# Loading expert numbers into TensorE's registers four slots ahead

**Trace summary.** How to read it: one execution, slowest core, us unless ns; L and a number is a source line. 1 busy time by engine, 2 the same in 40 slices (tenths; PEclk the granted TensorE clock), 3 DMA queues, 4 the chain that set the end, 5 groups by cost and what they waited for, 6 DMA issues and landing times.

```text
span 518.0 us, 9869 instructions
## 1 busy us (share of the span) xinstructions
PE 433.3 (84%) x2805; PEld 388.1 (75%) x2805; DVE 310.4 (60%) x879; ACT 272.5 (53%) x658; POOL 223.4 (43%) x244
## 2 busy tenths in 40 slices
PE   1879969784598359996999999966999999999994
PEld 1546524383598149995999999965999999999993
DVE  6999848876844767552755555532555555555552
ACT  2669879082223146663666666632454555555551
POOL 2245100000574057777777644450444444444443
PEclk9989979976555669997999999996999999999999
DMA  7744000000111325313555421115532332331000
GB/s 213 212 121 123 22 1 0 0 0 1 32 56 55 77 77 141 91 54 116 158 158 152 128 71 69 52 39 167 167 90 80 94 96 85 89 90 45 27 30 21
DMA packets 38478, 42.71 MB, mean 82 GB/s; under 512 B 6879, under 2 KB 31502, under 8 KB 38432
## 3 DMA queue, kind: packets, MB, share of 16 engines
q1 hardware_dynamic: 30704, 24.92, 18.6%
q0 software_dynamic: 7728, 17.19, 9.7%
HBM read 23.08 MB, written 20.39 MB: 84 GB/s over the span
## 4 chain that ended last, share of the span: by engine, by line
PE 78%; DVE 12%; issue 4%; ACT 2%; DMA 2%; POOL 2%; SPq 0%; POOLq 0%; ACTq 0%; DVEq 0%
PE ps L866 26%; PE ps L881 17%; PE ps L873 8%; PE ps L764 5%; PE ps L779 5%; PE ps L811 4%; PE ps L852 4%; PE ps L796 2%; PE ps L805 2%; PE ps L756 2%; PE ps L785 1%; DVE st L507 1%; DMA list<-big 1%; DMA big<-list 1%; PE ps L822 1%
## 5 line engine op out<-in xcount | busy, mean ns | idle before, releaser
L718 DVE TENSOR_TENSOR big<-ps,big 128x341 f32<-128x341 f32 x142 | 73.0, 514 | 114.3 <-ACT big L416 113.9
L866 PE MATMUL ps<-w13s,zTh 128*128 x568 | 127.8, 348 | 0.0
L881 PE MATMUL ps<-w2s,hTs 114*128 (+1 forms) x852 | 119.1, 276 | 0.2
L416 ACT ACTIVATE big<-ps 128x341 f32<-128x341 f32 x142 | 64.8, 457 | 95.7 <-PE ps L866 94.3
L294 POOL DMA_INDIRECT list<-rows,place x64 | 61.8, 965 | 119.6 <-DVE rows L647 100.7
L307 POOL DMA_INDIRECT out_rows<-big x71 | 69.7, 982 | 95.6 <-DVE big L724 89.0
L881 PEld LDWEIGHTS ps<-w2s,hTs 114*128 114x128 f32 (+1 forms) x852 | 106.8, 192 | 0.6 <-issue 0.6
L866 PEld LDWEIGHTS ps<-w13s,zTh 128*128 128x128 f32 x568 | 90.8, 196 | 0.2
L301 POOL DMA_INDIRECT list<-big x71 | 70.5, 993 | 42.2 <-DVE big L724 28.0
L873 PE MATMUL ps<-ident,big 128*114 128x128 f32 x426 | 70.1, 273 | 0.2
L420 ACT ACTIVATE hTs<-ps 114x384 f32<-114x384 f32 x142 | 68.9, 485 | 1.8 <-PE ps L873 1.8
(11 more groups left out here) (143 smaller groups left out, 468.2 us busy)
## 6 DMA issues: line engine op xcount, KB each, us to landing
big<-list SPq DMA_DIRECT2D x71, 131.0 KB, 2.1
big<-list SPq DMA_DIRECT2D x71, 67.0 KB, 2.1
st<-w_t SPq DMA_DIRECT2D x8, 341.0 KB, 6.5
list<-blank SPq DMA_DIRECT2D x9, 131.0 KB
list<-big POOLq DMA_INDIRECT x71, 2.6
out_rows<-big POOLq DMA_INDIRECT x71, 2.3
list<-rows,place POOLq DMA_INDIRECT x64, 2.3
w2s<-w_t SPq DMA_DIRECT2D x8, 114.0 KB
```

The source lines that it names most:

```text
L416: S.activation(sil[:, g % 2, :], ps13[g % 2][:, 0:HF], ACT.Silu).then_inc(silu_ok, 1)
L718: V.tensor_tensor(hsl[:, g % 2, 0:HF], ps13[g % 2][:, HF:2 * HF], sil[:, g % 2, :], ALU.mult).then_inc(h_ok, 1)
L866: ins = mm(o, z[:, b, :], w13_at(e, part, c0, n), start=st, stop=sp_)
L881: ins = mm(psy[g % 2], hTs[0:k, g % 2, j * P:(j + 1) * P], w2_at(e, j, k), start=(j == 0), stop=(j == 2))
```

**Timings so far.**

| | before |
|---|---|
| median of 3 runs (lowest to highest) | 519.02 us (518.95 to 519.58) |
| profiled execution, its own time | 519.78 us |
| span of the profiled execution | 518.0 us |
| TensorE matmul busy | 433.3 us (84%) |
| TensorE weight load busy | 388.1 us (75%) |
| VectorE busy | 310.4 us (60%) |
| ScalarE busy | 272.5 us (53%) |
| GpSimd busy | 223.4 us (43%) |
| share of TensorE in the chain that ended last | 78% |
| share of "issue" in that chain | 4% |

**Computes.**

```python
x = x + _L0_gnn_ref(_layernorm(x, axis=-1), adj, ...)
x = x + _L0_ffn_ref(_layernorm(x, axis=-1), router_w, w1, w2, w3)
# inside _L0_ffn_ref, with flat = x.reshape(-1, C):
probs = jax.nn.softmax(flat @ router_w.T, axis=-1)
topk_probs, topk_idx = jax.lax.top_k(probs, TOP_K)
...
h1 = jnp.einsum('nc,ehc->neh', flat, w1)
h3 = jnp.einsum('nc,ehc->neh', flat, w3)
h = jax.nn.silu(h1) * h3
y = jnp.einsum('neh,ech->nec', h, w2)
out = jnp.einsum('ne,nec->nc', gates, y)
```

**Patch.** Before each pass the first eight expert numbers are loaded. The next eight are loaded in the middle of a batch, between h13 and hT of its fifth slot, four slots ahead of their first use. A load may now run across a border of two stages, and waits for the part of the table that holds its last entry. Loads that began at a border (slots 17 and 37) are gone; the dictionary of registers is no longer emptied between the passes.

```diff
+            ex = {}
+
+            def fetch(n0, n1):
+
+                if n1 > n0:
+                    last = sum(n1 - 1 >= n for n in DUE[:-1]) + 1 if n1 <= FIRST else STAGES + 1
+                    pe.wait_ge(tabled, last)
+                    ex.update(zip(range(n0, n1), experts(n0, n1)))
+
             for a, b in ((0, FIRST), (FIRST, NI)):
-                ex = {}
+                fetch(a, a + BATCH)
                 for g in range(a, b + 2):
-                    if g in [a, *DUE] or (g < b and (g - a) % BATCH == 0):
-                        s = sum(g >= n for n in DUE[:-1])
-                        pe.wait_ge(tabled, s + 1 if g < FIRST else STAGES + 1)
-                        ends = [n for n in (*DUE, NI) if n > g][0]
-                        n1 = min(ends, g + BATCH - (g - a) % BATCH)
-                        if g < b:
-                            ex.update(zip(range(g, n1), experts(g, n1)))
                     if g == a:
                         zT(a)
                     if g + 1 < b:
                         zT(g + 1)
                     if g < b:
                         h13(g, ex[g])
+                    if (g - a) % BATCH == BATCH // 2:
+                        fetch(g + BATCH // 2, min(g + BATCH // 2 + BATCH, b))
                     if a < g <= b:
                         hT(g - 1)
                     if g >= a + 2:
```

**Forecast.** From about 194 us on, TensorE was taken to bound the kernel, with 5.4 us idle in 8 waits at loads. Of that 3 to 5.4 us would go, giving 515.4 us, 8 times in 10 between 513.0 and 518.4.

**After the run.** The kernel now needs 0.6% less time.

The changed kernel takes 515.67 us (median of 4 runs, 514.8 to 516.77) beside 518.99 us for the kernel before (median of 4, 517.9 to 519.58). The ratio is 0.994, with a 95% interval of 0.9914 to 0.9965: 3.3 us faster.

A forecast was written before the change was run, and what follows sets the result against it.

The forecast's parts named there:

- Being four slots early is worth nothing in itself: Loads on TensorE: if a load holds up all that follows, only the work queued ahead of it counts.
- The load would start 0.52 us after the last result of VectorE: Load behind h13: 0.52 us after L714's end at 405.08, so it starts near 405.6 us.
- some 1.8 us of work would cover it: Load behind h13: about 1.8 us of queued work covers a load of 1.97 us, against about 1.5 before.
- 0.3 us or less would stay of each gap: TensorE's gaps at loads in the second pass: 0.3 us or less stays of each 0.67 us.
- an end of h13 near 407.4 us: Followed slot without a gap: zT starts near 406.38, h13 ends near 407.4, from their 0.28 and about 1 us.
- 3 to 5.4 us go from the path of the end: Second pass: of 5.4 us idle in 8 waits ahead of zT, 3 to 5.4 us goes.
- A load might take 0.6 us at the new place: Loads behind h13: where the first pass's 0.6 us returns, all the idle time goes.
- The strongest way to the other side: Load latency grows with queued work; gaps return behind h13, 0.2 us longer on 8 loads: 520.6 us; slower by over 0.2%: 0.07.
- The two short loads at the stage borders: Register loads: the change removes these two of 20 loads and moves the rest behind h13.
- All the idle time lies in the second pass: TensorE's waits at loads: 5.4 us in 8 waits, all in the second pass; the first pass's loads cost nothing.

**Why the prediction was right, and where it was off.**

The forecast was 515.4 us, between 513.0 and 518.4; measured were 515.67 us.

The main cause: a load of eight expert numbers holds up TensorE's instruction stream for its whole length, about 2 us in the second pass, and the change put it where more work is queued ahead of it. At the head of a slot 1.48 us of a load were covered and a gap of 0.67 us stayed; behind h13 it was 1.77 us, with a gap of 0.31. In the second pass the idle time in such gaps went from 5.4 to 2.5 us, and the pass itself from 164.2 to 160.7 us.

- *Being four slots early is worth nothing in itself.* It held. With the loads four slots early but at the head of the slot, the gaps summed to 5.3 us and the second pass took 164.5 us, as before; with the loads behind h13 but only one slot early it took 161.2 us, nearly the whole gain. The place in the stream did it, not the distance.
- *The load would start 0.52 us after the last result of VectorE that TensorE's stream waits for ahead of it, some 1.8 us of work would cover it, and 0.3 us or less would stay of each gap.* In the gap that was followed it started 0.6 us after and 1.77 us were covered. The seven gaps that stayed in the second pass were 0.28 to 0.46 us, 0.35 in the mean; in the gap that was followed, hT's first matmul starts another 0.13 us after the load's end. The rule was right, the size a little short. The 1.8 us came out by luck in part: it rests on an end of h13 near 407.4 us, while the figures given for it (406.38 + 0.28 + about 1) make 407.66. Measured, zT and h13 overlap and take 1.22 us together, and without a gap zT starts 0.16 us before y has ended, which would give 407.44.
- *3 to 5.4 us go from the path of the end, all of it if loads become short.* The lower end came about, but this is the mis-sized term: the idle time in front of one instruction is not the whole price of a gap. A gap of 0.67 us made its slot 0.82 us longer and the next one 0.10, and the eight gaps together cost 7.4 us and not 5.4, as the second pass showed when they were gone. By the move the idle time of the second pass fell by only about 3.0 us, while the pass fell by 3.5. The point forecast came near by luck: a saving in idle time that was taken too large met a price per microsecond of idle time that was taken too small.
- *A load might take 0.6 us at the new place, as it does in the first pass.* It didn't: 1.94 to 2.06 us for eight numbers, as before. What makes it long is where its entries lie. Most loads of the first pass start at a multiple of eight columns; the second pass's entries begin at column 71, so none of its loads does. With those entries one column later, in a table two columns wider, the kernel before took 509.66 us (517.8 on the same chip unshifted), its loads of eight about 0.6 us, the second pass 156.8 us and not 164.2, and no gap was left.
- *The strongest way to the other side: the load takes longer the more work is queued ahead of it, 520.6 us.* It didn't: 1.93 to 2.02 us for eight numbers of the second pass before, 1.94 to 2.06 behind h13.
- *The two short loads at the stage borders would be removed.* They were, and it hardly shows: the first pass took 168.00 us before and 167.76 after. One of them was not short: the load of seven numbers at the border of slot 17 took 1.82 us and left 0.52 us idle. This gap is gone, but a later wait of the same pass, for VectorE, grew from 5.13 to 5.87 us.
- *All the idle time lies in the second pass.* This was read from the waits that end on issue, and missed that border gap, which the trace puts down to ScalarE; with it gone, the first pass took only 0.24 us less.

The Trainium skill, in "Runtime: NRT & Kernel Launch", section "Instruction fetch mechanics", puts a TENSOR_LOAD at about 200 ns per register even in bulk, where it speaks of the register loads that the runtime adds to a kernel. The trace of the kernel before, whose loads read a table in SBUF, is close to that from columns 37 and 135 (0.23 us for each entry beyond the first), but eight entries from column 24 took 0.59 us, 0.07 each; here the measurement decides. The Trainium skill, in "DMA: Bandwidth & Descriptors", section "Latency and other measured facts", states a floor of about 600 ns for a tensor_load; a TENSOR_LOAD of one entry took 0.31 us in this trace, so it isn't one here.

**What to carry to other kernels.**

In this kernel a register load cost what of its length was not covered by work already queued on its engine, so place it behind the longest run of queued work and look at that, not at how far ahead of its first use it stands. Better still, shorten it: let the entries of a load start at a multiple of eight 4-byte columns (whether four would do was not run); here that took 7.4 us off the second pass where the move took 3.5, and made the move superfluous (156.8 us with the shift alone, 157.1 with both). To price a gap, measure the step from slot to slot around it, not the idle time alone: the work of neighbouring steps overlaps, and a gap takes the overlap away too (0.67 us idle cost 0.92).

**What was not expected of the hardware.**

The length of a load from the table goes with the place of its entries more than with their number: 0.59 us for eight at column 24 and 0.60 for five at 32, 0.78 for three at 37, 1.93 to 2.02 for eight at column 71 and every eighth after it. That fits, for loads that start at a multiple of eight, a group of four being fetched as one piece and other entries one by one, and all entries one by one for the other loads: seven entries from column 136, four pieces by this reading, took 1.07 us in the kernel before with the table shifted and 1.06 in the changed one, and 0.310 + 3 x 0.23 is an estimate of 1.0. Whether the pieces are fetched so was not measured by itself, nor whether a start at four columns is as good as one at eight. The place isn't all: eight entries from column 8 took 0.61 us before and 1.00 after the change, for a reason that no run here shows.

A load also holds up instructions that don't need its values: neither zT nor hT reads an expert number, and at the gaps of the second pass each starts only after the load ahead of it has ended. The load of 1.97 us at 404.9 us ended near 406.87 and zT's weight load followed at 407.02; the load of 1.95 us at 378.2 us of the changed kernel ended near 380.15 and hT's followed at 380.25.
